# Two early loads move from SyncE's DMA queue to ScalarE's

### What is the reference?

```python
# cond: x is rows x 1024, W 1024 x 1024, E = 8 experts of rank R = 16
base = einsum('btd,od->bto', x, W)
logits = einsum('btd,ed->bte', x, Wr) + one_hot(language_ids) * 5.0
topw, topi = top_k(logits, 2)
gates = sum(one_hot(topi, E) * softmax(topw)[..., None], axis=-2)
h = einsum('btd,erd->bter', x, A)
y = base + 2.0 * einsum('bter,bte,eor->bto', h, gates, B)
# ffn, with its own low rank
h = einsum('bsd,nrd->nbsr', y, lora_A)
coef = 2.0 * lora_weights
lora_out = einsum('nbsr,nor->bso', h, lora_B * coef)
out = x + einsum('bsd,od->bso', y, W_ffn) + bias + lora_out
```

### What was edited?

The load of the coefficients and that of the second factor's first half leave SyncE's program and become the first two instructions of ScalarE's, coefficients first. The second half of the second factor stays on SyncE's queue. All that follows on SyncE moves up.

```diff
             def load_low_rank(h):
                 sp.dma_start(lora[:, AF_STAGE[h], :], lora_a[:, halves[h]]).then_inc(af_loaded[h], 16)
-                sp.dma_start(lora[:, BF_STAGE[h], :], lora_b[:, halves[h]]).then_inc(bf_loaded[h], 16)
-                if h == 0:
-                    sp.dma_start(coef[:, :], lora_weights.rearrange("(e a) -> e a", a=1)
-                                 .unsqueeze(1).to_broadcast([E, R, 1])).then_inc(coef_loaded, 16)
+                if h == 1:
+                    sp.dma_start(lora[:, BF_STAGE[h], :], lora_b[:, halves[h]]).then_inc(bf_loaded[h], 16)
...
+            act.dma_start(coef[:, :], lora_weights.rearrange("(e a) -> e a", a=1)
+                          .unsqueeze(1).to_broadcast([E, R, 1])).then_inc(coef_loaded, 16)
+            act.dma_start(lora[:, BF_STAGE[0], :], lora_b[:, halves[0]]).then_inc(bf_loaded[0], 16)
             hi_af(0)
             hi_bf(0)
             hi_af(1)
```

### Where does the old version spend its time?

How to read it: one execution, slowest core, us unless ns; L and a number is a source line. 1 busy time by engine, 2 the same in 40 slices (tenths; PEclk the granted TensorE clock), 3 DMA queues, 4 the chain that set the end, 5 groups by cost and what they waited for, 6 DMA issues and landing times.

```text
span 333.2 us, 4230 instructions
## 1 busy us (share of the span) xinstructions
PE 324.4 (97%) x1544; PEld 271.4 (81%) x1544; DVE 196.5 (59%) x444; ACT 101.4 (30%) x186; POOL 39.6 (12%) x29
## 2 busy tenths in 40 slices
PE   6999999999999997899999999999999999999996
PEld 6788888888888886788888888888888888888884
DVE  2955166354621689947846945954963972972731
ACT  3657153332422536304213303312321421421000
POOL 0678341102220300000000000000000000000000
PEclk9999999999999999999999999999999999999999
DMA  6786221011102136245234233342442532502002
GB/s 205 272 244 198 96 65 63 0 63 66 46 17 72 56 134 213 75 147 183 57 109 173 81 127 109 131 142 91 131 141 79 160 100 90 189 0 96 31 30 96
DMA packets 15291, 36.48 MB, mean 109 GB/s; under 512 B 2088, under 2 KB 2088, under 8 KB 15272
## 3 DMA queue, kind: packets, MB, share of 16 engines
q1 hardware_dynamic: 15272, 36.22, 32.5%
HBM read 27.83 MB, written 8.39 MB: 109 GB/s over the span
## 4 chain that ended last, share of the span: by engine, by line
PE 86%; DVE 8%; ACT 2%; issue 2%; DMA 1%; SPq 0%; DVEq 0%; ACTq 0%
PE ps L954 43%; PE ps L898 9%; PE ps L900 9%; PE ps L895 9%; PE ps L940 4%; PE ps L965 3%; PE ps L966 2%; PE ps L967 2%; PE ps L941 2%; DVE diff L601 1%; DMA coef<-in_lora_weights 1%; PE ps L871 1%; DVE x_A L651 1%; PE ps L869 1%; PE ps L873 1%
## 5 line engine op out<-in xcount | busy, mean ns | idle before, releaser
L954 PE MATMUL ps<-diff,x_S 128*128 128x512 f32 x288 | 78.3, 401 | 0.2 <-DVE x_nat L803 0.2
L803 DVE TENSOR_TENSOR x_nat<-ps,x_nat 128x512 f32<-128x512 f32 x56 | 38.5, 690 | 61.9 <-PE ps L967 52.8
L954 PEld LDWEIGHTS ps<-diff,x_S 128*128 128x128 f32 x288 | 50.3, 189 | 8.1 <-DVE x_nat L803 0.4
L898 PE MATMUL ps<-f_lo,w_hi 128*128 128x512 f32 x144 | 56.1, 390 | 0.0
L895 PE MATMUL ps<-f_hi,w_lo 128*128 128x512 f32 x144 | 56.0, 389 | 0.0
L954 PE MATMUL ps<-direct,x_A 128*128 128x512 f32 x192 | 44.8, 389 | 0.0
L954 PEld LDWEIGHTS ps<-direct,x_A 128*128 128x128 f32 x192 | 36.0, 188 | 7.5
L900 PE MATMUL ps<-f_hi,w_hi 128*128 128x512 f32 x144 | 35.6, 389 | 0.0
L898 PEld LDWEIGHTS ps<-f_lo,w_hi 128*128 128x128 f32 x144 | 27.0, 188 | 5.8 <-DVE f_lo L564 0.3
L895 PEld LDWEIGHTS ps<-f_hi,w_lo 128*128 128x128 f32 x144 | 27.0, 188 | 5.6
L900 PEld LDWEIGHTS ps<-f_hi,w_hi 128*128 128x128 f32 x144 | 27.0, 188 | 5.6
(11 more groups left out here) (102 smaller groups left out, 431.3 us busy)
## 6 DMA issues: line engine op xcount, KB each, us to landing
raw_A<-in_xt SPq DMA_DIRECT2D x32, 256.0 KB, 2.7
x_nat<-in_xn SPq DMA_DIRECT2D x16, 512.0 KB, 4.2
out_t<-x_nat SPq DMA_DIRECT2D x32, 256.0 KB, 2.1
raw<-in_w_blocks SPq DMA_DIRECT2D x9, 512.0 KB, 3.3
raw<-in_ffn_w SPq DMA_DIRECT2D x8, 512.0 KB, 4.5
lora<-in_lora_a SPq DMA_DIRECT2D x2, 256.0 KB, 3.9
lora<-in_lora_b SPq DMA_DIRECT2D x2, 256.0 KB, 4.1
raw<-in_a SPq DMA_DIRECT2D x1, 512.0 KB, 3.6
```

Of the source, the lines that this page charges most:

```text
L803: nc.vector.tensor_tensor(quarter, ps[:, 3 * (q % 2) + bank, :], quarter, add).then_inc(done, 1)
L898: nc.tensor.matmul(dst, hi[:, c, :], f_lo[h][:, c, :], start=False, stop=False)
L954: ins = nc.tensor.matmul(dst, x[:, i, c, :], right(RIGHT[name], c, j), start=(first and n == 0), stop=(n == 3 * KH - 1), skip_group_check= ...
```

### What were the times without the change?

| what | value |
|---|---|
| time, median of 3 runs | 335.92 us (335.45 to 336.14) |
| profiled execution | 335.39 us, span in the trace 333.2 us |
| TensorE (PE) busy | 324.4 us, 97% of the span |
| VectorE (DVE) busy | 196.5 us, 59% |
| ScalarE (ACT) busy | 101.4 us, 30% |
| chain that ended last | PE 86%, DVE 8%, ACT 2%, issue 2%, DMA 1% |
| DMA, mean over the span | 109 GB/s |
| loads of the low-rank factors | 256 KB each, 2.8 to 5.3 us from issue to landing; those of the second factor 4.1 us (median of 2) |

### What happened to the run time?

The edit cost 1.2% of the run time.

The changed kernel takes 339.25 us (median of 6 runs, 339.01 to 339.83) against 335.34 us (335.01 to 336.14) before: ratio 1.0117, 95% interval 1.0101 to 1.0132, or 3.9 us slower. The forecast was 334.6 us, within 333.5 to 336.2.

What follows compares the result with a forecast made beforehand. The start was taken as bound by TensorE's first low-rank product, waiting for ScalarE's high half of the second factor. An earlier start (0.65 us) plus fewer slow matmuls (0.65 us) gave 335.9 - 1.3 = 334.6 us, range 333.5 to 336.2.

Steps and rivals of the forecast that it cites:

- when the factor and the coefficients land: Kernel start: factor lands between 4.3 and 5.6 us, coefficients at 4.6; start taken as 4.9 us, 0.65 us won.
- The coefficients' own term: Coefficients' load at the start: issued 0.92 us earlier, same 3.88 us to landing, arriving at 4.6 instead of 5.53 us.
- the hole: DMA engines, 4.00 to 5.30 us, 54 GB/s: two queues fill part, bringing FFN weights earlier; no separate time given.
- The rival named: ScalarE's 1.28 us table load precedes its DMA issues; product 0.4 to 1.0 us later, 336.6 us; slower by over 0.2%: 0.15.
- The second gain: TensorE's first eight or so matmuls: a shorter wait saves some 0.20 us slow steps, counted as 0.65 us.

### Why was the prediction wrong?

**The main cause.** The change put the second factor's load behind the coefficients' load on ScalarE's queue, and at the same time let SyncE's large loads run beside it. On that queue the coefficients' 128 pieces of 4 bytes went out from 2.71 to 6.34 us, the factor's first piece started only at 5.99 us, and the load landed at 9.32 us, 7.33 us after its issue. The first product waited for it until 10.18 us instead of 6.33 us: 3.85 us, most of the 4.3 us between the two profiled executions and close to the 3.9 us between the medians. Both conditions are needed for that. With the factor alone on ScalarE's queue and the coefficients on SyncE's the kernel took 335.56 us beside 335.28 us before, with the coefficients alone there 335.82 us, and neither difference can be told from none. With both there, but SyncE issuing nothing behind its first load until the factor had landed, the same load took 2.88 us; with the coefficients' load taken away and SyncE as busy as in the changed kernel, it took 4.2 us.

**The step that failed: when the factor and the coefficients land.** The prediction let the factor land between 4.3 and 5.6 us, its issue at 1.50 us plus the 2.8 to 4.1 us that such loads had taken. The load took 7.33 us, nearly twice the upper bound. That the factor would share the engines with the FFN weights was said but given no time, and its place behind the coefficients on the new queue was not priced at all. The profile before held a warning: the first half of this factor, ahead of the coefficients, had taken 3.0 us to land, and the second half, behind them and the first FFN load, 5.3 us. The 4.1 us is the median of these two, not a bound. The issue was late too, at 1.99 us, since issuing the coefficients took 1.21 us on ScalarE and not the 0.77 us that SyncE had needed. The coefficients' own term failed as well. With the 3.88 us of before they were to land at 4.6 us; they landed at 6.68 us, 1.15 us later than before the change though issued 0.90 us earlier. Even with the factor in time the product would have started at about 7.5 us, an estimate from this landing and the 0.77 us from ScalarE's start to the product.

**The step that had the sign wrong: the hole.** The prediction read the low transfer rate between 4.00 and 5.30 us as the coefficients' tiny pieces holding up the large loads, and expected two queues to fill part of it. The reading was right: without that load the rate from 3.0 to 4.5 us is 361 GB/s. The conclusion was wrong: on a queue of their own the pieces slow down the large loads as before, only earlier (27 GB/s from 3.0 to 4.5 us), and the large loads slow down the pieces (3.6 us from first to last, against 1.3 us with SyncE held back). The Trainium skill, page "DMA: Bandwidth & Descriptors", section "Issuing engines are not separate DMA queues", says that loads issued from several engines run on the same 16 DMA engines and interleave, and that only the time to initiate them is saved. The trace agrees that nothing more is won: the first FFN load was issued at 1.18 us instead of 2.47 us and landed at 8.0 us instead of 7.4 us.

**What held.** TensorE's start is bound by the low rank's second factor, and a delay there reaches the end: 3.85 us at the first product, 4.3 us at the end of the same profiled execution. The rival named, the table load ahead of the issues, did not happen; it ran at 2.37 us, behind both.

**The second gain was real, but went the other way here.** The prediction counted on fewer slow matmuls (0.43 us a step) after a shorter wait. With a wait of 0.41 us (SyncE held back) or 0.75 us (no load of the coefficients) the product soon stepped 0.23 us. In the second of these the first product came only 0.23 us earlier than in the kernel before, and the ninth 1.5 us earlier; the whole kernel gained 1.3 us. Its chain of work shows the step:

```profile
6.88 0.50 PE ps L874
7.38 0.23 PE ps L870
```

After the changed kernel's 4.87 us the steps stayed at 0.43 us until 16.1 us, fourteen matmuls instead of eight.

**What stays open.** The runs show that the small pieces and the large loads hold each other up, and what it costs. Why pieces of 4 bytes do so, and why the coefficients take 7.02 us when they stand second on ScalarE's queue, the records don't show. Nor was the factor issued late without the coefficients ahead of it, so its place on the queue and its later issue (1.99 us instead of 0.73 us) are not told apart. In the changed kernel it landed between the loads that SyncE had issued just before and just after it (8.65 and 9.99 us). Without the coefficients' load, one that SyncE issued at 2.11 us landed at about 7.5 us. If the factor, issued at 1.99 us, had fared no worse than that load, the later issue alone would explain at most 2.5 of the 4.4 us between its landings at 4.96 and 9.32 us, and the pieces the other 1.8 us or more; this is an estimate.

### What carries over to other kernels?

With a second DMA queue the coefficients and the first FFN load were issued earlier here, and both landed later: before a load is moved, look at what will stand ahead of it on the new queue and what will then run beside it. Where both loads gate, their order is not enough: with the 4-byte pieces ahead of the factor on ScalarE's queue the kernel took 339.25 us, with the factor ahead 337.62 us, and before the change 335.3 us. Time to landing is read from a row only for the same place in the queue and with the same loads beside it. When two moves come in one change, try each alone: here either cost nothing that could be measured, and the pair cost 1.2%.

### What had not been expected of the hardware

- 512 bytes of coefficients cost more than their transfer. With the load replaced by a write of constants on chip, so that the coefficients of the input are left out, but in the changed kernel's order, the kernel took 334.39 us: 1.3 us less than the kernel before beside it, and 4.9 us less than the changed kernel took in a set of its own.
- Issuing the load of the coefficients took 0.77 and 0.78 us on SyncE (two kernels) and 1.18 to 1.21 us on ScalarE (four kernels).
- A granted clock of 1.00 in a view can stand for no record at all. In the changed kernel the trace records 0.50, the level of 1.2 GHz, from 9.33 to 16.15 us, after TensorE had stood idle from 5.3 us; the steps are 0.43 us until 16.1 us and 0.23 us behind. In the kernel before, the view shows 1.00 (2.4 GHz) over steps just as slow. But the trace of that execution holds no record of the clock before 10.06 us, and the view counts such time as 1.00; the first record, 1.00 at 10.06 us, stands where the steps become 0.23 us. So the 1.00 over the slow steps, which the prediction quoted, was not measured. Busy time in stretches, the changed kernel first, then the kernel before:

```profile
10.18:16.00 5.82, 5.82 (x14) 4.46 (x15) 4.21 (x6) 3.16 (x5) 1.28 (x1) 0.50 0.33 130
```

```profile
6.33:9.90 3.57, 3.57 (x8) 2.71 (x9) 1.96 (x3) 1.26 (x2) 0.37 (x1) 1.00 1.03 411
```

In both a matmul takes 0.42 to 0.45 us (5.82 / 14, 3.57 / 8). The step is the surer sign.
